# Attention scores in four 32-row tiles of TensorE instead of one tall matmul each

### What does this kernel compute?

```python
h = _layernorm(x) * (1 + ca) + sa
q, k, v = h @ Wq + bq, h @ Wk + bk, h @ Wv + bv          # 16 heads of 8
q = q * cos_pos + _rotate_half_interleaved(q) * sin_pos  # k likewise
scores = jnp.einsum('bhqd,bhkd->bhqk', q, k) / jnp.sqrt(HD)
ctx = jnp.einsum('bhqk,bhkd->bhqd', softmax(scores), v)
x = x + ga * ctx
h = _layernorm(x) * (1 + cb) + sb
x = x + gb * ffn(h)   # 8 experts: silu(h @ Wg) * (h @ Wu) @ Wd, weighted by the routing
```

### What does the change do?

A score becomes three accumulating passes of 24 or 25 contraction rows: one operand holds the three parts of a value in 24 rows (`held`), the other brings one part at a time, repeated three times (`moved`). The operands lie four times in SBUF, at partitions 0, 32, 64 and 96, so that a pass is four matmuls in four 32-row tiles of the array: two for exps (lanes 0 and 1), two for maxima (lanes 2 and 3). A step is cut in two halves; after each half's passes come eight of the sixteen contexts. TensorE's loop over the pairs is unrolled. The rest of the diff: the loads of weights are reordered, the projection of the values moves from between the projections of q and k to between the first tiles of maxima, with its bias and gate applied elsewhere; the splits go to two DRAM layouts; in the feed-forward TensorE is one expert further ahead.

```diff
 
 SPLITS = 3
 BLOCK = HD * SPLITS
-ROWS = BLOCK * SPLITS
-SHIFT_ROW = ROWS
-ROWS_E = ROWS + SPLITS
+LANE = 32
+SHIFT_ROW = BLOCK
+ROWS_E = BLOCK + 1
...
@@ -110,15 +112,15 @@
 
 
         v_sb = sb("v_sb", [P, NT, D])
-        parts = sb("parts", [P, 2, SPLITS, S], BF16)
-        qk_q = sb("qk_q", [P, 2, S], BF16)
-        qk_k = sb("qk_k", [P, 2, S], BF16)
...
             def head_rows(h, b):
 
                 rows_of = head_columns(h)
-                qs = split_dram[0, rows_of]
-                ks = split_dram[1, rows_of].rearrange("d j n -> (d j) n")
-                for r in range(SPLITS):
-                    sp.dma_start(qk_q[r * BLOCK:(r + 1) * BLOCK, b, :],
-                                 qs[:, r:r + 1, :].broadcast_to([HD, SPLITS, S])).then_inc(heads[b], 16)
-                    sp.dma_start(qk_k[r * BLOCK:(r + 1) * BLOCK, b, :], ks).then_inc(heads[b], 16)
+                held_q = rows_dram[0, rows_of].rearrange("d j n -> (d j) n")
+                held_k = rows_dram[1, rows_of].rearrange("d j n -> (d j) n")
+                for lane in (2, 3):
+                    row = LANE * lane
+                    half = slice(2 * (lane - 2), 2 * (lane - 1))
+                    src = blocks_dram[1, rows_of, half].rearrange("d b j n -> d (b j n)")
+                    dst = moved[row:row + BLOCK, b, 0:2].rearrange("p b j n -> p (b j n)")
+                    sp.dma_start(held[row:row + BLOCK, b, :], held_q).then_inc(heads[b], 16)
+                    sp.dma_start(dst, src.unsqueeze(1).broadcast_to([HD, SPLITS, SPLITS * S // 2])).then_inc(heads[b], 16)
+                for lane in (0, 1):
+                    row = LANE * lane
+                    src = blocks_dram[0, rows_of].rearrange("d b j n -> d (b j n)")
+                    dst = moved[row:row + BLOCK, b].rearrange("p b j n -> p (b j n)")
+                    sp.dma_start(held[row:row + BLOCK, b, :], held_k).then_inc(heads[b], 16)
+                    sp.dma_start(dst, src.unsqueeze(1).broadcast_to([HD, SPLITS, SPLITS * S])).then_inc(heads[b], 16)
 
             def shift_rows(unit, ul):
 
                 b, j, e = (ul // NB) % 2, ul % NB, ul % 2
                 sp.wait_ge(mT_ok, unit + 1)
-                rows = qk_q[SHIFT_ROW:SHIFT_ROW + SPLITS, b, j * BANK:(j + 1) * BANK]
-                rows = rows.rearrange("g (b c q) -> g b c q", b=TPB, c=TPB)
+                rows = moved[SHIFT_ROW:SHIFT_ROW + LANE + 1:LANE, b, j].rearrange("l g (b c q) -> l (g b) c q", b=TPB, c=TPB)
                 for cc in range(TPB):
-                    sp.dma_start(rows[:, :, cc, :], mTs[32 * cc:32 * cc + SPLITS * TPB, e, :]).then_inc(shift[e], 16)
-
-            sp.wait_ge(split_out, 16 * 2 * NB)
...
                     t = n * TPB + cc
-                    mm(ps[:, 4 + n % 2, cc * D:(cc + 1) * D], hT[:, t * P:(t + 1) * P], w_sb[:, 4, :],
-                       start=True, stop=False)
-                    last = mm(ps[:, 4 + n % 2, cc * D:(cc + 1) * D], ones_row[0:1, :], b_row[0:1, 4, :],
-                              start=False, stop=True)
+                    last = mm(ps[:, n % 2, cc * D:(cc + 1) * D], hT[:, t * P:(t + 1) * P], w_sb[:, 4, :],
+                              start=True, stop=True)
                 last.then_inc(vproj, 1)
+
+            def bias_columns(first):
+                for i in range(first, first + 2):
+                    last = mm(ps[:, 6, 4 + i:5 + i], b_row[0:1, i, :], ones_row[0:1, 0:1], start=True, stop=True)
+                last.then_inc(col_mm, 1)
...
             project(3)
+            pe.wait_ge(w_rot, 4)
             project(4)
-            pe.wait_ge(wv_in, 32)
+            project(5)
+            project(6)
+            project(7)
+
+            def max_pass(mu, half, g):
+
+                b = mu // NT % 2
+                for lane in (2, 3):
+                    row = LANE * lane
+                    ins = mm(ps[:, MB + 2 * half + lane - 2, :], held[row:row + BLOCK, b, mu % NT * P:(mu % NT + 1) * P],
+                             moved[row:row + BLOCK, b, half, g, :], start=(g == 0), stop=(g == SPLITS - 1))
+                    if g == SPLITS - 1:
+                        ins.then_inc(m_full, 1)
...
             pe.wait_ge(hT_ok, NB)
-            project_values(0)
-            project(5)
-            project_values(1)
-            project(6)
-            project_values(2)
-            project(7)
-            project_values(3)
-
...
+            pe.wait_ge(query0, 2 * 16)
             for tile in range(PRO):
                 if tile == UNIT:
-                    pe.wait_ge(query0_rest, SPLITS * (NB - 1) * 16)
-                for i in range(NB):
-                    score(tile, tile, i)
-
-            def context(p, k, first=False):
+                    pe.wait_ge(query0_rest, 2 * 16)
+                for half in range(2):
+                    pair_free(tile, half)
+                    for g in range(SPLITS):
+                        max_pass(tile, half, g)
+                if tile == 0:
+                    pe.wait_ge(rope, 2 * NB)
+                    pe.wait_ge(wvg_ok, 1)
+                if tile < NB:
+                    project_values(tile)
+
+            def context(p, k, half, first=False):
 
                 b, g, step = k // NT % 2, k % UNIT, PAIR * p + k
-                if k % NT == 0:
-                    pe.wait_ge(vh_ok, 2 * p + b + 1)
-                if g == 0 and not (first and k == 0):
...
+                if half == 0:
+                    if k % NT == 0:
+                        pe.wait_ge(vh_ok, 2 * p + b + 1)
+                    if g == 0 and not (first and k == 0):
+                        pe.wait_ge(ctxT_ok, PAIR_UNITS * p + k // UNIT)
+                pe.wait_ge(p_done, NB * step + 2 * half + 2)
+                for i in range(2 * half, 2 * half + 2):
                     kt = UNIT * g + i
                     slot = probs[:, (NB * k + i) % PSLOTS, :].rearrange("p (b c q) -> p c b q", b=TPB, c=TPB)
                     for cc in range(TPB):
                         last = mm(ps[32 * cc:32 * cc + 32, ACC, 0:P].rearrange("p (b q) -> p b q", b=TPB),
                                   v_head[:, b, kt, :], slot[:, cc], start=(kt == 0), stop=(kt == NT - 1))
-                last.then_inc(pv_done, 1)
+                if half == 1:
+                    last.then_inc(pv_done, 1)
...
-                    for i in range(NB):
-                        q = NB * k + i
-                        kt = UNIT * g + i
-                        before = previous(q)
-                        if last and q >= LONE + WIDE:
-                            before = q - WIDE
-                        elif last and q >= LONE:
-                            before = LONE - 1
-                        if last and q == LONE + RING:
-                            pe.wait_ge(m_done, 2 * H * NT)
-                        if not first or q >= RING:
-                            pe.wait_ge(p_done, p * PQ + before + 1)
-                        mm(ps[:, exp_bank(q, last), :], qk_k[0:ROWS_E, b, kt * P:(kt + 1) * P],
-                           qk_q[0:ROWS_E, b, j * BANK:(j + 1) * BANK], start=True, stop=True).then_inc(s_full, 1)
+                    for half in range(2):
+                        for i in (2 * half, 2 * half + 1):
+                            q = NB * k + i
+                            before = previous(q)
+                            if last and q >= LONE + WIDE:
+                                before = q - WIDE
+                            elif last and q >= LONE:
+                                before = LONE - 1
+                            if last and q == LONE + RING:
+                                pe.wait_ge(m_done, 2 * H * NT)
+                            if not first or q >= RING:
+                                pe.wait_ge(p_done, p * PQ + before + 1)
                         if do_max:
-                            score(PAIR * p + mu, mu, i)
-                    if k > 0:
-                        context(p, k - 1, first)
-                    elif not first:
-                        context(p - 1, PAIR - 1)
+                            pair_free(PAIR * p + mu, half)
+                        for part in range(SPLITS):
+                            for lane in (0, 1):
+                                q = NB * k + 2 * half + lane
+                                kt = UNIT * g + 2 * half + lane
+                                row = LANE * lane
+                                ins = mm(ps[:, exp_bank(q, last), :], held[row:row + ROWS_E, b, kt * P:(kt + 1) * P],
+                                         moved[row:row + ROWS_E, b, j, part, :],
+                                         start=(part == 0), stop=(part == SPLITS - 1))
+                                if part == SPLITS - 1:
+                                    ins.then_inc(s_full, 1)
+                            if do_max:
+                                max_pass(mu, half, part)
+                        if k > 0:
+                            context(p, k - 1, half, first)
```

(158 more changed lines are left out.)

117 lines of the change are left out of this document (63 added, 54 removed).

### What did one profiled run look like?

How to read it: one execution, slowest core, us unless ns; L and a number is a source line. 1 busy time by engine, 2 the same in 40 slices (tenths; PEclk the granted TensorE clock), 3 DMA queues, 4 the chain that set the end, 5 groups by cost and what they waited for, 6 DMA issues and landing times.

```text
span 943.2 us, 28394 instructions
## 1 busy us (share of the span) xinstructions
PE 895.0 (95%) x10804; PEld 476.7 (51%) x10804; DVE 757.3 (80%) x1146; ACT 575.2 (61%) x1100; POOL 124.6 (13%) x456
## 2 busy tenths in 40 slices
PE   5979999999899998999899989998999999999898
PEld 3514555555445554555455545554555555565465
DVE  5687888888768886888688868886888888867866
ACT  3316777777657775777577756775677777762221
POOL 4551111111111110111011110110111111120000
PEclk9958999999979998999899989999999999999999
DMA  4341000000000001000100010001000000000000
GB/s 161 100 117 37 3 27 3 27 10 20 17 14 2 27 2 29 2 27 2 28 2 27 2 28 2 27 2 28 2 7 22 19 11 3 3 2 1 12 12 23
DMA packets 20207, 21.00 MB, mean 22 GB/s; under 512 B 5959, under 2 KB 17290, under 8 KB 20090
## 3 DMA queue, kind: packets, MB, share of 16 engines
q1 hardware_dynamic: 19220, 18.56, 6.8%
q10 hardware_dynamic: 870, 0.66, 0.2%
HBM read 14.23 MB, written 4.19 MB: 20 GB/s over the span
## 4 chain that ended last, share of the span: by engine, by line
PE 90%; DVE 4%; issue 3%; DMA 1%; ACT 1%; POOL 1%; SPq 0%; ACTq 0%; POOLq 0%; DVEq 0%
PE ps L1011 28%; PE ps L1052 27%; PE ps L984 24%; PE ps L1097 2%; PE ps L1083 2%; PE ps L1084 2%; PE ps L932 2%; DVE m_part L676 1%; DVE o_sb L869 1%; DMA w_sb<-in_L_attn_Wk_dram 1%; PE ps L943 1%; DVE hh L855 1%; PE ps L941 0%; PE ps L1026 0%; PE ps L1020 0%
## 5 line engine op out<-in xcount | busy, mean ns | idle before, releaser
L676 DVE TENSOR_REDUCE m_part<-ps 128x1 f32<-128x1024 f32 x512 | 607.7, 1218 | 124.3 <-PE ps L984 123.4
L546 ACT ACTIVATE probs<-ps 128x512 f32<-128x512 f32 x1024 | 531.7, 603 | 256.5 <-PE ps L1052 256.3
L1052 PE MATMUL ps<-qk_q,qk_k 75*128 75x512 bf16 x1024 | 396.9, 391 | 19.9 <-issue 19.0
L984 PE MATMUL ps<-qk_k,qk_q 72*128 72x512 bf16 x1024 | 402.3, 396 | 4.8 <-ACT v_sb L504 2.7
L1011 PE MATMUL ps<-probs,v_head 128*32 128x128 f32 x8192 | 283.6, 280 | 0.0
L1011 PEld LDWEIGHTS ps<-probs,v_head 128*32 128x32 f32 x8192 | 212.5, 111 | 112.6 <-ACT probs L546 102.9
L1052 PEld LDWEIGHTS ps<-qk_q,qk_k 75*128 75x128 bf16 x1024 | 101.2, 99 | 170.3 <-issue 73.6
L984 PEld LDWEIGHTS ps<-qk_k,qk_q 72*128 72x128 bf16 x1024 | 101.2, 100 | 109.8 <-issue 12.6
L408 POOL TENSOR_TENSOR m_split<-m_max,zeros 128x4 bf16<-128x4 f32 x64 | 12.7, 198 | 605.3 <-DVE m_max L684 605.3
L558 ACT ACTIVATE sg<-ps 128x512 f32<-128x512 f32 x32 | 19.0, 597 | 69.6 <-PE ps L1084 69.6
L1097 PEld LDWEIGHTS ps<-wd_sb,hh 128*128 128x128 f32 x256 | 33.0, 192 | 25.3 <-DVE hh L855 14.3
(11 more groups left out here) (117 smaller groups left out, 271.4 us busy)
## 6 DMA issues: line engine op xcount, KB each, us to landing
qk_q<-qk_split_scratch SPq DMA_DIRECT2D x45, 96.0 KB
qk_k<-qk_split_scratch SPq DMA_DIRECT2D x45, 96.0 KB
qk_q<-mTs SPq DMA_DIRECT2D x256, 0.8 KB
qk_split_scratch<-parts SPq DMA_DIRECT2D x8, 384.0 KB, 2.9
x_sb<-_attn_hidden_states_dram SPq DMA_DIRECT2D x4, 256.0 KB, 5.6
probs<-in_cos_dram SPq DMA_DIRECT2D x2, 512.0 KB, 8.3
probs<-in_sin_dram SPq DMA_DIRECT2D x2, 512.0 KB, 9.7
out_dram<-o_sb SPq DMA_DIRECT2D x4, 256.0 KB, 2.3
```

The source lines that it names most:

```text
L546: nc.scalar.activation(probs[:, q % PSLOTS, :], ps[:, exp_bank(q, last), :], ACT.Exp, scale=SCALE).then_inc(p_done, 1)
L676: nc.vector.tensor_reduce(m_part[:, mu // UNIT % 2, mu % UNIT, half:half + 1], ps[:, bank:bank + 2, :].rearrange("p a n -> p (a n)"), AX_X ...
L984: mm(ps[:, MB + i, :], qk_q[0:ROWS, b, mu % NT * P:(mu % NT + 1) * P], qk_k[0:ROWS, b, i * BANK:(i + 1) * BANK], start=True, stop=True).th ...
L1052: mm(ps[:, exp_bank(q, last), :], qk_k[0:ROWS_E, b, kt * P:(kt + 1) * P], qk_q[0:ROWS_E, b, j * BANK:(j + 1) * BANK], start=True, stop=Tru ...
```

### How long did it take before?

| what | us |
|---|---|
| median of 3 executions (lowest, highest) | 946.6 (939.29, 948.47) |
| the profiled execution, own time | 945.04 |
| its span in the profile | 943.2 |
| TensorE matmul busy in the span | 895.0 (95%) |
| TensorE weight load busy | 476.7 (51%) |
| VectorE busy | 757.3 (80%) |
| ScalarE busy | 575.2 (61%) |
| start of the first step's scores | 69.1 |
| mean granted TensorE clock (1 is full speed) | 0.96 |

### What was expected?

The prediction took TensorE to bound the long middle stage, with a new wait for the exps setting the step; 946.6 + 36 (steps) - 45 (loop) - 10 (prologue) - 3 (tail) = 925 us, range 865 to 975 us.

### What happened to the run time?

The kernel now needs 7.6% more time.

The changed kernel takes 1017.05 us (median of 4 executions, 1011.33 to 1020.15) against 945.88 us: 1.0757 times as long, 95% interval 1.0683 to 1.0831. The forecast was 925 us, with 865 to 975 us as the range.

What follows compares the result with a forecast made beforehand.

Steps and rivals of the forecast that it cites:

- The row tiles overlap: TensorE's scores in the middle stage: four row tiles stream at once, eight matmuls become six passes, gaining 0.47 us a step.
- The strongest case named for the other side: Score passes: tiles overlap only partly, 0.30 us a pass, step 3.3 us, kernel about 1,000 us; slower by over 1%: 0.22.
- The wait for the exp: Middle stage: each half step waits for the first exp of the half before, 1.5 us with a semaphore.
- The unrolled loop: TensorE's loop over the pairs: writing it out removes 19.0 us of waits and the lower clock after them; 45 us counted back.
- A step is then 3.0 us: Middle stage: a step takes 0.14 us more than the undisturbed one, +36 us over 256 steps.
- The prologue: Before the middle stage: value projections, 9.8 us of the chain, move behind VectorE's reductions; 10 us counted as gained.
- The tail: End of the kernel: 3 us counted as gained.

### Why was the prediction wrong?

The main cause of the slowdown is the wait that the change puts between the half steps. A half step fills two of the three PSUM banks of the exps, so the next one can't start until the first exp of the one before has freed its bank: 1.535 us a half step, where TensorE alone needs 1.33 us. A step of two halves lasts 3.07 us; undisturbed, the old kernel's took 2.86 us. Shortening each exp by 0.21 us, with all of TensorE's work kept, brought the half step to 1.33 us and the kernel to 952.57 us. With half of the maxima left out, the kernel took 1012.91 us with three banks for the exps and 880.02 us with four (and the small transfers of the maxima queued ahead of the large ones).

The prediction had this wait, and nearly its price. The step that failed is the next one: it took this wait for the only one, so that all 256 steps of the stage last 3.0 us. It expected 22 us less than before, and the span of the profile grew by 73.1 us. Of these 95 us some 50 us are other waits in the stage of the exps, 18 us the exp wait's own size, 18 us the prologue, 7 us the loop and 1.5 us the tail.

Point by point:

- **The row tiles overlap: right.** Three passes of four matmuls start 0.21 to 0.22 us apart, and with nothing to wait for, a half step takes 1.33 us, 2.66 us a step, where 2.65 us was forecast. The strongest case named for the other side, tiles that overlap only in part with 0.30 us a pass, did not come; that its total of about 1,000 us lies near the measured 1017.05 us is luck. The Trainium skill, "TensorEngine Tiling (Array Packing)", Key Properties, says that different tiles can run matmuls in parallel; the trace agrees, with four of them started within 0.02 us. The Trainium skill, "TensorEngine Tiling (Array Packing)", PSUM Bottleneck, warns that after a fourfold speedup of TensorE "PSUM copy may become bottleneck"; here it was not ScalarE's capacity, for ScalarE was busy for 59% of the span, but the length of one exp in a ring of three banks.
- **The wait for the exp: right mechanism, a little short.** The prediction had 1.5 us a half step and 3.0 us a step; measured were 1.535 and 3.07 us. Over 256 steps that is 18 us too little.
- **The unrolled loop: right, and some us too much.** The prediction counted back 45 us for TensorE's loop, which the change writes out; the kernel before with nothing but this took 905.99 us, 40 us less (37.7 us in the stage of the exps). So against that kernel the rest of the change costs 111 us. The 45 us were taken from 56 us of disturbance in a stage of 788 us, but this stage takes in the start of the feed-forward, whose first activation starts at 843.99 us: the exps of the kernel before run for 769.6 us, 38 us over 256 steps of 2.86 us.
- **"A step is then 3.0 us" for all 256 steps: the step that failed.** It priced one wait and took the rest of the stage to be undisturbed. The stage of the exps has a mean of 836.2 / 256 = 3.27 us a step. Above the 3.07 us of the exp wait come:
  - The wait for VectorE's transpose in every fourth step, 0.32 us on the changed kernel's timeline; shortening the reduction ahead of it took 16.8 us off the stage. The prediction read from VectorE's two reductions of 1.218 us that it would not set the pace, but its order does: the transpose stands behind a whole reduction, and TensorE, cutting its contexts in halves, asks for it 0.76 us into a step instead of 1.85 us.
  - One half step in eight, the last ahead of a new unit of four steps, lasts 1.68 us (0.15 us 64 times, some 10 us). The program has one wait more there, and with four banks for the exps (and half of the maxima left out) these half steps took 1.33 us like the others; that it is this wait which costs 0.15 us was not tested by itself.
  - The first nine half steps take 24.55 us, not 13.8 us: at their start the clock is low (0.50 from 56 to 75 us; until about 87 us a matmul takes 0.61 us, later 0.39 us), and there is a wait of 6.33 us, below.
  - Of the remaining 13 us of the stage 4.8 us go with two stops of TensorE for which the trace has no releaser (1.20 us up to 764.98 us, with the granted clock at 0.50 from 767 to 769 us, and 1.77 us up to 818.60 us), and some 3 us with seven half steps of 2.18 us, one to a pair of heads, in which TensorE waits for a reduction.
- **The prologue: wrong sign.** 10 us were counted as gained, since the projection of the values left the chain. The first matmuls of the maxima did start 11 us earlier (first line: before, then after; the reordered loads of the weights are in this too), but the later ones had to wait:

```profile
51.88 1.86 PE L984 MATMUL ps<-qk_k,qk_q 72*128 72x512 bf16 x4 [2.71 <-ACT v_sb L504]
40.74 2.74 PE L1013 MATMUL ps<-moved,held 24*128 24x512 bf16 x12
67.71 2.74 PE L1013 MATMUL ps<-moved,held 24*128 24x512 bf16 x12 [8.18 <-DMA held<-qk_rows_scratch]
```

  The stage of the exps began 8.0 us later (77.7 us after 69.7 us). The chain of the changed kernel in the prologue is one of transfers: every split block is now written in two layouts, 16 transfers in place of 8, whose issue on SyncE holds 14.5 us of the chain between 35.8 and 51.1 us, and the operands of the later tiles wait for the last of them. Start, length and piece, cut from that chain:

```profile
51.13 4.15 DMA qk_blocks_scratch<-parts
55.34 3.42 SPq L265
58.82 8.84 DMA held<-qk_rows_scratch
...
79.19 9.24 DMA wd_sb<-in_L_ffn_Wd_dram
...
88.49 3.35 POOL wd_sb L463 x8
```

  The last lines are the wait in the stage's start: GpSimd is held by a weight of the feed-forward that landed at 88.4 us (68.1 us in the kernel before), and the second unit's maxima stand behind it.
- **The tail: 3 us were counted, 1.5 us came.**

The terms against the growth of the span by 73.1 us: loop -37.7 us (769.6 to 731.9 us in the stage), exp wait 256 x 0.21 = +54 us, transpose +17 us, the 1.68 us half steps +10 us, the first nine half steps +11 us, prologue +8 us, tail -1.5 us; together +61 us. The two stops and the seven half steps that wait for a reduction are some 8 of the other 12 us; the rest is not put down to a line.

### What carries over to other kernels?

Before an engine is made to work in larger bites, count the buffers: with three banks and bites of two, producer and consumer take turns, and the chain through both (here 1.535 us) sets the pace though neither is full. Price every wait that the new order meets, the ones in each fourth step too, by the order of the instructions on the other engine and not by its busy share. And when a wait is removed, look at the transfers next: with half of the maxima left out, a fourth bank alone took the kernel only from 1012.91 to 1004.88 us, because TensorE then waited for small transfers queued behind large ones, and the order of that queue brought another 125 us.

### What did the runs show of the hardware?

- Matmuls of 24 or 25 rows in four 32-row tiles, into four PSUM banks, run fully side by side: twelve of 512 columns take 3 x 0.217 us, and where TensorE had no other wait, a half step with six of them took as long as one with twelve, 1.33 us. By difference, going from them to the contexts (32-column tiles) and back costs an estimated 0.24 us a time: 1.33 us less 0.65 us of passes and 0.44 us of contexts. The 0.44 us are what eight contexts more add, 1.01 us for sixteen in the kernel before, less 0.57 us for eight.
- A short wait costs more than its length. With half of the maxima left out and four banks, TensorE stood for 2.65 us and then ran at 1.2 GHz for some 13 us; the mean clock of that run, with twelve such waits, was 0.86, while the same work without these waits had 0.96.
- A loop's end on TensorE in the kernel before cost a wait of some 4 us and then about 5 us at half clock; the same kernel with the loop written out has no such wait between 180 and 800 us. The changed kernel, written out too, has two stops of TensorE without a releaser in its trace, of 1.20 and 1.77 us.
